# A GRU's update gate and its candidate product kept in PSUM instead of SBUF

### Which function is being tuned?

```python
x = emb[item_seq]                     # [512, 200, 128]; 12500 items
def step(h, x_t, m_t):                # m_t: item is not 0
    mx = x_t @ W + b_i
    mh = h @ U + b_r
    z = sigmoid(mx[:, :D] + mh[:, :D])
    r = sigmoid(mx[:, D:2*D] + mh[:, D:2*D])
    hh = tanh(mx[:, 2*D:] + r * mh[:, 2*D:])
    h_new = z * h + (1.0 - z) * hh
    return where(m_t, h_new, h)
probs = softmax(h_last @ Wout + bout)
```

### What was edited?

ScalarE writes z into the PSUM bank that held the update gate's sum, over that sum. VectorE reads z from there, writes zc over it and reads zc from there for h; a new semaphore makes zc wait for zh, which reads the z that zc overwrites. TensorE may write the bank again only after h, so the update gate's part of the input (a product in the first 10 steps, two transposes in the others) moves behind the products of the state for the reset gate and the candidate, and its wait for z goes.

```diff
@@ tiles and semaphores
-        z = chain_tiles("z")
-        zc = chain_tiles("zc")
+        s_zh = per_chain("zh_ready")
@@ TensorE, first 10 steps: x_gates
                 pe.matmul(cand_x[c], W_sb[:, 2 * D:3 * D], xT[c][:, :], start=True, stop=False, skip_group_check=True)
-                if t > 0:
-                    pe.wait_ge(s_z[c], t)
+
+            def x_update(t, c):
+
                 pe.matmul(update_sum[c], W_sb[:, 0:D], xT[c][:, :], start=True, stop=False, skip_group_check=True)
@@ TensorE, the other steps: transpose_rows
-                t = RAW + turn * RING + s
                 for i, k in enumerate(CHAINS[c]):
-                    for n, (dst, g) in enumerate(((reset_sum[c], 1), (cand_x[c], 2), (update_sum[c], 0))):
+                    for n, (dst, g) in enumerate(((reset_sum[c], 1), (cand_x[c], 2))):
                         if n == 0:
                             pe.wait_ge(s_slot[s][k], turn * 16 + (32 if s < RAW else 16))
-                        if n == 2 and i == 0:
-                            pe.wait_ge(s_z[c], t)
-                        last = pe.matmul(dst[:, i * P:(i + 1) * P], ring_row(s, k, g), ident[:, :],
-                                         start=(i == 0), stop=False, is_transpose=True, skip_group_check=True)
+                        pe.matmul(dst[:, i * P:(i + 1) * P], ring_row(s, k, g), ident[:, :],
+                                  start=(i == 0), stop=False, is_transpose=True, skip_group_check=True)
+
+            def transpose_update(s, c):
+
+                for i, k in enumerate(CHAINS[c]):
+                    last = pe.matmul(update_sum[c][:, i * P:(i + 1) * P], ring_row(s, k, 0), ident[:, :],
+                                     start=(i == 0), stop=False, is_transpose=True, skip_group_check=True)
                 last.then_inc(s_free[c], 1)
@@ TensorE, order of a half-step (chain 0; the same for chain 1)
                     transpose_rows(turn, s, 0)
                     h_gates(t, 0)
+                    transpose_update(s, 0)
                     pe.wait_ge(s_pre[1], t)
                     h_update(0)
@@ ScalarE
-                act.activation(z[c][:, :], update_sum[c], ACT.Sigmoid, bias=b_gates[:, 0:1]).then_inc(s_z[c], 1)
+                act.activation(update_sum[c], update_sum[c], ACT.Sigmoid, bias=b_gates[:, 0:1]).then_inc(s_z[c], 1)
@@ VectorE
-                    dve.tensor_tensor(zh[c][:, :], z[c][:, :], h[c][:, :], ALU.mult)
-
+                    dve.tensor_tensor(zh[c][:, :], update_sum[c], h[c][:, :], ALU.mult).then_inc(s_zh[c], 1)
+
+                    dve.wait_ge(s_zh[c], t + 1)
                     dve.wait_ge(s_tanh[c], t + 1)
-                    dve.scalar_tensor_tensor(out=zc[c][:, :], in0=z[c][:, :], scalar=1.0, in1=cand[c][:, :],
+                    dve.scalar_tensor_tensor(out=update_sum[c], in0=update_sum[c], scalar=1.0, in1=cand[c][:, :],
                                              op0=ALU.subtract, op1=ALU.mult).then_inc(s_zc[c], 1)
                     dve.wait_ge(s_zc[c], t + 1)
-                    dve.tensor_tensor(h[c][:, :], zh[c][:, :], zc[c][:, :], ALU.subtract).then_inc(s_h[c], 1)
+                    dve.tensor_tensor(h[c][:, :], zh[c][:, :], update_sum[c], ALU.subtract).then_inc(s_h[c], 1)
```

More of the change, by code:

```diff
@@ L402, in _ @@
                     h_gates(t - 1, 1)
+                    x_update(t - 1, 1)
                     pe.wait_ge(s_pre[0], t)
@@ L407, in _ @@
                 h_gates(t, 0)
+                x_update(t, 0)
                 if t > 0:
@@ L412, in _ @@
             h_gates(RAW - 1, 1)
+            x_update(RAW - 1, 1)
             pe.wait_ge(s_pre[0], RAW)
@@ L424, in one_turn @@
                     h_gates(t, 1)
+                    transpose_update(s, 1)
                     pe.wait_ge(s_pre[0], t + 1)
```

### What does the profiler show before the change?

How to read it: one execution, slowest core, us unless ns; L and a number is a source line. 1 busy time by engine, 2 the same in 40 slices (tenths; PEclk the granted TensorE clock), 3 DMA queues, 4 the chain that set the end, 5 groups by cost and what they waited for, 6 DMA issues and landing times.

```text
span 1091.6 us, 15880 instructions
## 1 busy us (share of the span) xinstructions
PE 981.0 (90%) x5185; PEld 756.4 (69%) x5185; DVE 862.6 (79%) x2074; ACT 577.7 (53%) x1288; POOL 803.7 (74%) x820
## 2 busy tenths in 40 slices
PE   6899999999999999999999999888888888888885
PEld 5556887777777777777777776666666666666664
DVE  3344778888888888888888888888888888888886
ACT  3334655555555555555555555555555555555554
POOL 6574777777777777777777777777777777777773
PEclk9899999999999999999999999999999999999998
DMA  9997555555555555555555555555555555555552
GB/s 359 378 360 262 159 157 153 153 152 154 151 155 152 153 153 153 154 152 152 153 156 152 153 152 154 153 152 151 154 152 155 153 153 154 153 152 154 152 155 81
DMA packets 59696, 185.75 MB, mean 170 GB/s; under 512 B 14830, under 2 KB 16408, under 8 KB 59672
## 3 DMA queue, kind: packets, MB, share of 16 engines
q0 software_dynamic: 49920, 152.09, 49.4%
q1 hardware_dynamic: 8356, 32.47, 7.5%
q10 hardware_dynamic: 1396, 0.91, 0.3%
HBM read 159.35 MB, written 26.07 MB: 170 GB/s over the span
## 4 chain that ended last, share of the span: by engine, by line
DVE 29%; DMA 23%; PE 16%; issue 12%; ACT 11%; POOL 9%; DVEq 0%; SPq 0%; POOLq 0%; ACTq 0%
DMA arena<-table,row_table 21%; ACT cand L482 10%; DVE rh L541 10%; POOL arena L302 9%; DVE zc L549 9%; DVE pre L544 9%; PE bank L318 5%; PE bank L377 4%; DMA rows<-turned 1%; PE bank L383 1%; DVE h L552 1%; PE bank L389 1%; PE bank L385 1%; PE bank L358 1%; PE bank L362 1%
## 5 line engine op out<-in xcount | busy, mean ns | idle before, releaser
L302 POOL DMA_INDIRECT arena<-table,row_table x760 | 744.4, 979 | 241.0 <-issue 178.2
L377 PE MATMUL bank<-ident,arena 128*128 128x128 f32 x2280 | 346.5, 277 | 64.3 <-DMA arena<-table,row_table 63.9
L377 PEld LDWEIGHTS bank<-ident,arena 128*128 128x128 f32 x2280 | 269.4, 141 | 141.6 <-DMA arena<-table,row_table 103.0
L482 ACT ACTIVATE cand<-pre,bi 128x256 f32<-128x256 f32 x400 | 203.3, 508 | 280.4 <-DVE pre L544 280.4
L383 PE MATMUL bank<-h,U_sb 128*128 128x256 f32 x800 | 261.6, 409 | 22.5 <-DVE h L552 4.9
L549 DVE SCALAR_TENSOR_TENSOR zc<-z,cand 128x256 f32<-128x256 f32 x400 | 171.2, 428 | 92.9 <-ACT cand L482 92.9
L389 PE MATMUL bank<-h,U_sb 128*128 128x256 f32 x800 | 239.3, 381 | 0.0
L385 PE MATMUL bank<-h,U_sb 128*128 128x256 f32 x800 | 238.6, 380 | 0.0
L478 ACT ACTIVATE r<-bank,b_gates 128x256 f32<-128x256 f32 x400 | 185.1, 463 | 83.3 <-PE bank L383 82.2
L541 DVE SCALAR_TENSOR_TENSOR rh<-bank,br,r 128x256 f32<-128x256 f32 x400 | 191.8, 479 | 44.6 <-ACT r L478 34.2
L480 ACT ACTIVATE z<-bank,b_gates 128x256 f32<-128x256 f32 x400 | 189.3, 473 | 69.8 <-PE bank L389 69.8
(11 more groups left out here) (55 smaller groups left out, 165.8 us busy)
## 6 DMA issues: line engine op xcount, KB each, us to landing
table<-proj SPq DMA_DIRECT2D x24, 768.0 KB, 3.9
arena<-table,row_table POOLq DMA_INDIRECT x760, 3.1
arena<-in_L_rec_emb SPq DMA_DIRECT2D x12, 512.0 KB, 10.1
rows<-turned SPq DMA_DIRECT2D x12, 512.0 KB, 10.7
raw<-rows,row_table POOLq DMA_INDIRECT x40, 4.0
seq<-in_r_item_seq ACTq DMA_DIRECT2D x1, 400.0 KB, 10.3
table<-proj SPq DMA_DIRECT2D x2, 192.0 KB
out_probs<-probs SPq DMA_DIRECT2D x1, 200.0 KB, 2.6
```

Of the source, the lines that this page charges most:

```text
L302: pool.indirect_dma_start(ring_rows(s, k), None, table, bass.IndirectOffsetOnAxis(row_table[:, t, k:k + 1], 0)).then_inc(s_slot[s][k], 16)
L377: last = pe.matmul(dst[:, i * P:(i + 1) * P], ring_row(s, k, g), ident[:, :], start=(i == 0), stop=False, is_transpose=True, skip_group_ch ...
L482: act.activation(cand[c][:, :], pre[c][:, :], ACT.Tanh, bias=bi[:, 2:3]).then_inc(s_tanh[c], 1)
```

### What were the times without the change?

| what | before |
|---|---|
| median of 3 runs | 1090.4 us (1089.58 to 1093.35) |
| the profiled execution's own time | 1093.43 us |
| its span in the profile | 1091.6 us |
| TensorE (PE) busy | 981.0 us, 90% |
| VectorE (DVE) busy | 862.6 us, 79% |
| ScalarE (ACT) busy | 577.7 us, 53% |
| GpSimd (POOL) busy | 803.7 us, 74% |
| shares of the chain that ended last | DVE 29%, DMA 23%, PE 16%, issue 12%, ACT 11%, POOL 9% |
| granted TensorE clock, mean | 0.991 |

### What was expected?

The prediction took GpSimd's back-to-back gathers to bound the end: 1090.4 us less 24 us for shorter gathers gives 1066 us, plus 2 us for slower PSUM operands gives 1068 us, range 1062 to 1082 us.

### What happened to the run time?

Run time went down by 1.1%.

The changed kernel takes 1078.7 us (median of 4 runs, 1076.96 to 1079.9) against 1090.0 us before: the ratio is 0.9888, 95% interval 0.9863 to 0.9914. That is 1.1% faster, inside the range of the forecast, and about half of the 22 us forecast.

A forecast was written before the change was run, and what follows sets the result against it.

The forecast's parts named there:

- the 22 us forecast: Whole kernel: 24 us gained in the gathers, less 2 us for slower PSUM operands, from 1090.4 to 1068 us.
- The cause of the gain: GpSimd's gathers: without VectorE reads of two SBUF tiles each takes 0.945 us; 760 x 0.034 = 26 us, 24 counted.
- the price of the new arrangement in the loop: Compute loop, zc to zc: stays at 2.31 us, below the gathers' 2.50 us; slower PSUM operands cost 2 us.
- that term of 2 us: Operands in PSUM: slower access adds 2 us, from 1066 to 1068 us.
- estimate of 2.37 us: Compute loop: with the ring's lead it may grow to about 2.37 us before it, not the gathers, sets the end.
- What was said of z: Update gate: transposes behind the state's products make z about 0.3 us later; ScalarE's 1.06 us idle before the tanh absorbs it.
- The way in which it could have ended slower: zc and h, in series in the loop, lengthen it by 0.14 us to 2.45 us: 1096 us; chance of slower 0.08.

### Why was the prediction right in kind and its gain twice too large?

**The cause of the gain: right.** The prediction said that GpSimd's gathers (each fetches table rows for 128 sequences) set the end, and that a gather which starts while VectorE reads two SBUF tiles is held. The kernel after shows it: with z and zc in PSUM the mean gather fell from 0.979 to 0.945 us, the longest from 1197 to 962 ns, and the last gather ended at 1046.5 instead of 1075.5 us. The prediction worked this term out as 760 x 0.034 = 26 us and counted 24 of it, in case some long gathers had another cause; all 26 us were gained. The other 3 of the 29 us are an earlier start of the first gather, which differs by as much between two runs of the kernel before. That the two-tile reads are the cause was shown by moving them. With z alone in PSUM, so that only h reads two SBUF tiles, all 42 long gathers between 170 and 1020 us fell in h. With zc alone in PSUM, so that only zh and zc do, 144 of 145 fell in those. And of the gathers that started 0.06 to 0.25 us after the start of zc, 95 of 95 took 0.998 us or more while zc read two SBUF tiles, and 0 of 141 with z alone in PSUM.

The Trainium skill states the same rule: its page "SBUF — State Buffer", section "Who interferes with whom", says that a VectorE instruction with two SBUF inputs contends with a GpSimd instruction that reads SBUF, because its second input comes through a read interface that the two engines share. The traces agree: in the kernel before, 143 of 662 gathers took 1.00 us or more, and all of these but one ended 0.81 to 0.84 us after such a VectorE operation.

**The step that failed: the price of the new arrangement in the loop.** The prediction took 2 us off the gain for slower PSUM operands and kept the loop (from one zc to the next, one half-step) at 2.31 us, below the gathers' 2.50 us for a half-step. No run shows that term of 2 us. The mean times went from 424 to 418 ns for zh, from 428 to 433 for zc and from 432 to 421 for h; and with z and zc in PSUM, but zc in columns of its own so that it needn't wait for zh, the loop stayed at 2.31 us and the kernel took 1063.6 us. What was overlooked is that zc now has two waits, for zh and for the tanh, and that the one for the tanh is written second. That made the loop 2.39 us: zc started 0.11 us after the tanh instead of 0.03 us. The wait for zh alone, put into the kernel before with all tiles in SBUF, also gave 2.39 us. Over 380 half-steps 0.08 us is 30 us.

**Where half of the gain went.** The prediction estimated that above 2.37 us the loop and not the gathers would set the end. At 2.39 us it did: no instruction waited for a gather any more, GpSimd was done 30 us before the end, and VectorE's share of the chain that ended last rose from 29% to 50%. With the two waits merely exchanged, the kernel took 1063.2 us, 15 us less. So the main cause of the measured outcome is a gain of some 26 us in the gathers, of which the order of two waits took about 15 us back.

By the prediction's own terms a loop of 2.39 us gives 1066 + 380 x 0.02 = 1074 us, and 1078.7 us was measured. Its estimate of 2.37 us was thus a little high: an estimate from the two measured times, 2.39 - 15.5 / 380, puts the point from which the loop sets the end at about 2.35 us. That 1078.7 us still lies in the stated range, 1062 to 1082 us, is in part luck, since nothing in the prediction stood for a longer wait before zc.

**What was said of z: right.** The prediction had z about 0.3 us later through TensorE's new order, and this absorbed. Between 250 and 480 us, z ended 2.32 us after the h of its chain from the step before (median), where it had been 2.13 us. So it came 0.2 us later, and still 0.84 us before zh started. The loop with the new order and without the late wait takes 2.31 us, and with TensorE's old order and z and zc in PSUM the kernel took 1065.4 us.

**The way in which it could have ended slower** was named as zc and h made longer by PSUM operands, with a loop of 2.45 us. The loop did lengthen, from another cause, and by 0.08 instead of 0.14 us.

### What carries over to other kernels?

Where GpSimd issues gathers back to back and its gathers come in a short and a few long durations, look at what VectorE runs as the long ones start; one operand of each such operation in PSUM made all of them short here. Where an operation gets a second wait, write first the wait that is satisfied last (seen here for one pair of waits), or arrange the buffers so that the second one isn't needed, and look at the idle time before that operation in the loop and not only at durations. When one limit is lifted by 25 us, the next one has to be known to a few hundredths of a microsecond for each turn of the loop.

### What did the runs show of the hardware that was not expected?

- Of two waits written before one VectorE operation, the second became an instruction of its own (21 ns in the queue). When it was the one satisfied last, the operation started 0.11 us after the event, otherwise 0.03 to 0.04 us after it. In the late case the instruction of its own began 0.04 us after the tanh's end, and zc 0.05 us after that instruction's. This was seen for one pair of waits on VectorE only; why the 0.08 us arise is open.
- A held gather ended 0.80 to 0.84 us after the VectorE operation, and a free one takes 0.945 us: most of a held gather runs after the operation it waited for. Which part of it waits is not shown.
- VectorE is held too. In the kernel before, 116 of the 1200 operations zh, zc and h took 16 to 76 ns longer than their median. Beside each of them a gather had started between 0.02 us before and 0.05 us after the operation's start; it took 0.942 to 0.958 us, as a free one does, and the operation ended 0.454 to 0.458 us after that gather's start. In the kernel after there was none. Where a gather started 0.04 to 0.13 us ahead of such an operation (97 times between 170 and 1020 us), neither was held up. So a two-tile operation held a gather only if it had been running for about 0.05 us when the gather started: at 0.044 us the last gather was short (0.958 us), at 0.048 us the first was held (1.197 us).
- ScalarE's sigmoid for z took 448 ns with its output in PSUM and 473 ns with it in SBUF. TensorE's order is not the reason: with the new order and z in SBUF it took 474 ns. The Trainium skill, page "ScalarE: Activation LUTs", section "Step-by-step: what each stage is for", says that PSUM is the lower-latency destination for ScalarE; the three profiles agree.
- What held gathers cost doesn't add up by operation. Taking h's two-tile read away alone left the mean gather at 0.977 us, while taking those of zh and zc away left 0.955 us, of 0.979 us before and 0.945 us with none.
